# Two cross attentions written anew inside a two-layer perceiver block

## The chip, the cores and the metric

One of the eight cores of a Trainium2 chip runs the whole program. The metric is the device time of one execution, in microseconds. The core has five engines with an instruction order of their own: TensorE (PE, matrix products), VectorE (DVE), ScalarE (ACT), GpSimd (POOL) and SyncE (SP, which issues the DMAs here). They wait for one another by semaphores only. SBUF is the working memory of 128 partitions; PSUM has eight banks of 128 x 512 fp32 elements, into which TensorE writes.

## The reference

The program is two layers of cross attention, self attention or retention, and a mixture of experts, each on a layer norm and added to `x`. Only the two cross attentions are touched. With batch 4, 128 queries, 2048 keys, width 128, 16 heads of 8:

```
q, k, v = split_heads(layernorm(x) @ wq + bq), split_heads(ctx @ wk + bk), split_heads(ctx @ wv + bv)
logits  = q . k / sqrt(8)                       # [4, 16, 128, 2048]
layer 0: attn = softmax(logits + (1 - mask) * -1e9) * group_prob ; out = (attn . v) @ wo + bo
layer 1: attn = softmax(logits)                                  ; out =  attn . v
x = x + out
```

`mask` and `group_prob` are [4, 128, 2048], alike for all heads. All inputs and the output are fp32. The context `ctx` [4, 2048, 128] is the same in both layers.

## The kernel before

`cross_attention(layer, w, masked)` (L502) is called twice, with `masked` for layer 0 only. Each engine has a program of its own inside `nc.Block()`; a block ends with a meeting of all engines. Constants are made in a block of their own (L104), then `layer_norm` (L160) runs in a block, then the attention.

The keys of a batch come in four groups of 512 (`GK`). To prepare a group, its context rows are loaded, turned on TensorE (`turn`, L709) and copied by ScalarE to `ctxT`; `keys_step` (L730) makes the keys of all heads. A key is held as the sum of two fp16 parts: ScalarE writes the high part `k1` (L909), VectorE the rest `k2` (L1024) and the largest absolute key (L1027). SP stores both to DRAM per half batch and loads them back four times, so that `kstack` has, in each row of partitions, `k1, k1, k2, k2` for 32 dimensions, that is four heads (`store_keys`, `stack`, L591 to L614). `values_step` (L743) makes the values, which VectorE copies with their bias to `v` (L1035). In layer 0 a group's `group_prob` is turned too, to `gpT` (L759, L915), and the mask is counted per key into a bias of the exponential (`key_bias`).

A unit is a chunk of 128 keys times half of the heads (eight). There are 32 units a batch, 128 a layer. Per unit, TensorE makes the scores (`score`, L777: two products, 128 rows by 512 columns of fp16, the queries of four heads side by side in `q_blocks`, with zeros where a row belongs to another head), ScalarE the exponentials of 1024 columns (L946, `e_ring`), in layer 0 VectorE multiplies them by `gpT` (L1053, `g_ring`), and TensorE adds up values and, in layer 0, the sums of the exponentials (`mix`, L788): eight fp32 products whose 32 stationary columns go to one of four column groups of bank 4, and four more with a constant of ones to bank 5. In layer 1 the ones stand in the 9th column of the values. An fp32 product shows as two instructions. GpSimd copies the values of each chunk into `v_ring`, where each head has 32 columns, eight of them used (L684).

Order: the four groups of batch 0 are prepared first; then the loop goes over the units, with scores two units ahead of the values (`eight_units`, L814), and behind the units 2, 5 and 7 of each group a step of the preparation of the same group of the next batch. At the end of a batch ScalarE (layer 0) or VectorE (layer 1) copies the banks of values and sums, and TensorE waits for that before it clears them (L867). The sums are turned to reciprocals over 512 columns (L1076, L1160), and after the loop a second block (L1171) finishes the last batch and multiplies by `wo` (in layer 1 by an identity), in rows padded from 8 to 32.

Beside it a check of the range runs (`range_check`, L1092); if it finds the data unfit, `general_attention` (L204) computes the layer anew. Its blocks are there in both kernels and are skipped by a branch.

Of the kernel before, what the change touches and what calls it, by code (L numbers as in the profile page):

```python
# [12 lines left out]
AX_X = mybir.AxisListType.X  # L13

# [29 lines left out]
def perceiver_kernel(nc, A, out):  # L44
# [18 lines left out]
    with ExitStack() as ctx:  # L63
# [19 lines left out]
        quarter_rows = sb("quarter_rows", [P, 4])  # L83
# [3 lines left out]
        spread_den = sb("spread_den", [P, P])  # L87
# [11 lines left out]
        ident_dram = nc.dram_tensor("ident_scratch", [P, P], F32).ap()  # L99
        k_dram = nc.dram_tensor("k_scratch", [2, P, S2], F16).ap()  # L100
        ident_ready, ident_stored = sem("ident_ready"), sem("ident_stored")


        with nc.Block() as block:  # L104
            @block.sync
            def _(sp):
                sp.dma_start(x[:], A["x"].rearrange("b t d -> t b d")).then_inc(x_moved, 16)
                sp.wait_ge(ident_ready, 1)
                sp.dma_start(ident_dram, ident[:]).then_inc(ident_stored, 16)
                sp.wait_ge(ident_stored, 16)  # L110

            @block.vector
            def _(dve):
                chain = Chain(dve, const_ready)
                chain(nc.vector.memset(minus_half[:], -0.5))
                chain(nc.vector.memset(zero_bf[:], 0.0))
                chain(nc.vector.memset(ones32[:], 1.0))
                chain(nc.vector.memset(ones_bf[:], 1.0))

                dve.wait_ge(head_rows_ready, 1)  # L120
                chain(nc.vector.tensor_reduce(quarter_rows[:], head_rows[:].rearrange("p (g j) -> p j g", g=4), AX_X,
                                              ALU.add))

            @block.gpsimd
            def _(pool):
                chain = Chain(pool, pool_const_ready)
                chain(nc.gpsimd.memset(ident[:], 0.0))
                chain(nc.gpsimd.affine_select(out=ident[:], in_=ident[:], compare_op=ALU.not_equal, fill=1.0,
                                              base=0, pattern=[[-1, P]], channel_multiplier=1))
                nc.gpsimd.engine_nop().then_inc(ident_ready, 1)  # L130
                chain(nc.gpsimd.tensor_copy(ident_bf[:], ident[:]))

                chain(nc.gpsimd.memset(upper[:], 1.0))
                chain(nc.gpsimd.affine_select(out=upper[:], in_=upper[:], compare_op=ALU.is_ge, fill=0.0,
                                              base=0, pattern=[[1, P]], channel_multiplier=-1))
                chain(nc.gpsimd.tensor_scalar(neg_upper[:], upper[:], -1.0, None, ALU.mult))

                chain(nc.gpsimd.memset(future_bf[:], 0.0))
                chain(nc.gpsimd.affine_select(out=future_bf[:], in_=future_bf[:], compare_op=ALU.is_ge, fill=BIG_NEG,
                                              base=0, pattern=[[-1, P]], channel_multiplier=1))  # L140

                chain(nc.gpsimd.memset(head_rows[:], 1.0))
# [15 lines left out]
        norms = []  # L158

        def layer_norm(load):  # L160

            k = len(norms)
            norms.append(k)
            with nc.Block() as block:
# [6 lines left out]
                def _(dve):  # L171
                    dve.wait_ge(x_moved, 16)
                    for b in range(B):
                        nc.vector.bn_stats(bn[:, b, :], x[:, b, :]).then_inc(ln_stats, 1)
# [1795 lines left out]
```

## Time and profile before

| | us |
|---|---|
| median of 3 runs (lowest, highest) | 874.87 (873.79, 876.13) |
| the profiled execution | 875.58 |
| its span, first to last instruction | 873.9 |
| busy: PE, DVE, ACT, POOL | 720.3, 380.0, 413.3, 92.3 |
| granted clock of TensorE, mean | 0.873 |

Busy time is the sum of an engine's instructions; weight loads of TensorE (PEld) are counted apart and run beside its products. A timeline row gives the start, the duration and the number of instructions merged into it; the distance of two starts says more on TensorE than the durations, whose ends are modelled. Times are counted from the start of the span. The granted clock is a share of 2.4 GHz; its lower level is 0.50.

### The profile page before, as it was taken

The numbers are of one execution on the slowest core, as the hardware profiler recorded it, in microseconds if no ns is written. First come the engines' busy times: TensorE is split into PE (matmuls) and PEld (weight loads), VectorE is DVE, ScalarE is ACT, GpSimd is POOL, SyncE is SP. The second block draws the span as 40 slices with busy tenths as digits, with TensorE's granted clock in tenths as the row PEclk, the third lists the DMA queues.
The fourth block names the chain that finished last, engine by engine and source line by source line (L and its number), as shares of the span: only waits on it lengthen the run. The fifth ranks groups of instructions, "written<-read, shape, count | busy, mean of one in ns | idle before, by whom it ended". The sixth has DMA issues, their size and how long they took to land. (4 is left out here: it accounts for less than half of the span.)

```text
span 873.9 us, 18795 instructions
## 1 busy us (share of the span) xinstructions
PE 720.3 (82%) x7412; PEld 413.9 (47%) x7412; DVE 380.0 (43%) x608; ACT 413.3 (47%) x511; POOL 92.3 (11%) x165
## 2 busy tenths in 40 slices
PE   3689999999999727970899998679999999825398
PEld 2445545545544414660566555445454544413265
DVE  2367877977978912231400045421214140333134
ACT  1356777766767305410110122358888888602121
POOL 3102311212123000000000000101010101000000
PEclk9789999999999959995755599699999999966599
DMA  5453342331310032207000000363333232000400
GB/s 168 131 124 109 98 101 95 97 87 62 90 45 1 2 109 96 97 1 172 1 0 1 0 1 1 91 144 98 98 92 81 63 82 51 1 16 0 145 1 12
DMA packets 53158, 58.15 MB, mean 67 GB/s; under 512 B 9032, under 2 KB 35552, under 8 KB 52576
## 3 DMA queue, kind: packets, MB, share of 16 engines
q1 hardware_dynamic: 53088, 57.17, 24.2%
q8 instruction: 50, 0.82, 0.4%
q14 instruction: 20, 0.16, 0.1%
HBM read 46.34 MB, written 10.81 MB: 65 GB/s over the span
## 5 line engine op out<-in xcount | busy, mean ns | idle before, releaser
L1053 DVE TENSOR_TENSOR xa_g_ring<-xa_e_ring,xa_gpT 128x1024 f32<-128x1024 f32 x128 | 158.1, 1242 | 48.4 <-ACT xa_e_ring L946 46.0
L946 ACT ACTIVATE xa_e_ring<-banks,xa_key_bias 128x1024 f32<-128x1024 f32 x128 | 142.5, 1114 | 40.3 <-PE banks L782 39.4
L782 PE MATMUL banks<-xa_q_blocks,xa_kstack 128*128 128x512 f16 x512 | 155.1, 386 | 4.6 <-issue 2.6
L946 ACT ACTIVATE xa_e_ring<-banks 128x1024 f32<-128x1024 f32 x128 | 129.4, 1021 | 19.8 <-PE banks L782 14.5
L684 POOL COPY xa_v_ring<-xa_v 128x128 f32 x128 | 69.1, 541 | 382.6 <-PE banks L801 194.9
L796 PE MATMUL banks<-xa_g_ring,xa_v_ring 128*32 128x128 f32 x2048 | 83.3, 280 | 5.8 <-DVE xa_g_ring L1053 4.5
L796 PE MATMUL banks<-xa_e_ring,xa_v_ring 128*32 128x128 f32 x2048 | 82.3, 279 | 0.0
L801 PE MATMUL banks<-xa_e_ring,ones 128*32 128x256 f32 x1024 | 79.8, 381 | 0.0
L796 PEld LDWEIGHTS banks<-xa_g_ring,xa_v_ring 128*32 128x32 f32 x2048 | 49.1, 109 | 60.7 <-issue 53.1
L796 PEld LDWEIGHTS banks<-xa_e_ring,xa_v_ring 128*32 128x32 f32 x2048 | 48.2, 109 | 53.4 <-issue 50.5
L782 PEld LDWEIGHTS banks<-xa_q_blocks,xa_kstack 128*128 (+1 forms) x512 | 35.5, 98 | 75.4 <-issue 70.1
L1024 DVE SCALAR_TENSOR_TENSOR xa_k<-banks,xa_bk,xa_k 128x512 f32 (+1 forms) x32 | 24.0, 751 | 84.7 <-ACT xa_k L909 84.5
L194 PE MATMUL banks<-ident,xn 128*128 128x128 f32 x24 | 7.5, 467 | 48.8 <-DVE xn L182 48.8
L200 ACT ACTIVATE xT<-banks 128x512 f32<-128x512 f32 x6 | 3.6, 597 | 84.5 <-PE banks L194 84.5
L733 PE MATMUL banks<-xa_ctxT,xa_wk 128*128 128x512 f32 x64 | 38.8, 690 | 5.2 <-ACT xa_ctxT L904 3.2
L751 PE MATMUL banks<-xa_wv,xa_ctxT 128*128 128x128 f32 x256 | 40.3, 306 | 1.9 <-DVE xa_key_bias L1011 1.9
L751 PEld LDWEIGHTS banks<-xa_wv,xa_ctxT 128*128 128x128 f32 x256 | 35.0, 212 | 9.8 <-issue 7.8
L1035 DVE TENSOR_TENSOR xa_v<-banks,xa_bv 128x512 f32 (+1 forms) x32 | 22.0, 688 | 36.0 <-PE banks L751 36.0
L904 ACT ACTIVATE xa_ctxT<-banks 128x512 f32<-128x512 f32 x32 | 19.1, 598 | 38.3 <-PE banks L717 22.0
L1659 PE MATMUL banks<-ident,ffn_w 128*128 128x128 f32 x96 | 36.3, 480 | 0.8 <-DVE ffn_b2T L1694 0.8
L909 ACT ACTIVATE xa_k<-banks,xa_bk 128x512 f16<-128x512 f32 x32 | 22.0, 686 | 28.0 <-PE banks L733 28.0
L717 PE MATMUL banks<-ident,xa_ctx_rows 128*128 128x128 f32 x128 | 24.0, 317 | 11.1 <-DMA xa_ctx_rows<-in_ctx_dram 11.1
(282 smaller groups left out, 855.4 us busy)
## 6 DMA issues: line engine op xcount, KB each, us to landing
xa_kstack<-k_scratch SPq DMA_DIRECT2D x64, 256.0 KB, 5.4
xa_ctx_rows<-in_ctx_dram SPq DMA_DIRECT2D x32, 256.0 KB, 3.5
k_scratch<-xa_k SPq DMA_DIRECT2D x32, 256.0 KB, 2.3
xa_mask_i<-in_mask_BxSxS_ik_dram SPq DMA_DIRECT2D x4, 1024.0 KB, 6.0
xa_gp<-in_fside_BxSxS_dram SPq DMA_DIRECT2D x16, 256.0 KB, 3.4
ret_lam_scratch<-ret_lam SPq DMA_DIRECT2D x4, 512.0 KB, 4.0
ret_lamw<-ret_lam_scratch SPq DMA_DIRECT2D x4, 512.0 KB, 5.0
ffn_w<-in_L_ffn_W_dram SPq DMA_DIRECT2D x1, 1024.0 KB
```

Of the source, the lines that this page charges most:

```text
L684: nc.gpsimd.tensor_copy(v_ring[:, c % 2, :, 0:DH], v[:, b % 2, bass.ds(CPG * g + c, 1), :].rearrange("p a (h d) -> p (a h) d", h=H)).then_ ...
L717: last = nc.tensor.transpose(rows_bank(m)[:, c * P:(c + 1) * P], ctx_rows[:, c, :], ident[:])
L733: nc.tensor.matmul(bank[6][:], wk[:], ctxT[:], start=True, stop=True).then_inc(k_summed, 1)
L751: last = nc.tensor.matmul(bank[7][:, c * P:(c + 1) * P], ctxT[:, c * P:(c + 1) * P], wv[:], start=True, stop=True)
L782: last = nc.tensor.matmul(bank[r][:], cols(kstack[:, b % 2, r, :], c, P), q_blocks[:, b % 2, r, :, :].rearrange("p j t -> p (j t)"), start ...
L796: last = nc.tensor.matmul(bank[4][32 * c:32 * c + 32, r * P:(r + 1) * P], v_ring[:, k // 2, 4 * r + c, :], pv_in[:, k, 4 * rr + c, :], sta ...
L801: last = nc.tensor.matmul(bank[5][32 * c:32 * c + 32, 2 * hf * P:(2 * hf + 2) * P], ones32[:], e_ring[:, k, :, :].rearrange("p (r c) t -> ...
L909: nc.scalar.activation(cols(k1, g, GK), bank[6][:], ACT.Identity, bias=bk[:]).then_inc(k1_out, 1)
L946: nc.scalar.activation(e_ring[:, k, :, :].rearrange("p (r c) t -> p r (c t)", r=2), banks[:, 2 * (k % 2):2 * (k % 2) + 2, :], ACT.Exp, bia ...
L1024: nc.vector.scalar_tensor_tensor(out=cols(k2, g, GK), in0=bank[6][:], scalar=bk[:], in1=cols(k1, g, GK), op0=ALU.add, op1=ALU.subtract).th ...
L1053: nc.vector.tensor_tensor(g_ring[:, k, :, :], e_ring[:, k, :, :], bcast(weights, 1, 8), ALU.mult).then_inc(weighted_out, 1)
L1659: nc.tensor.matmul(ps, rows, ident[:], start=True, stop=False)
```

## The change

Both attentions become one block each, and their loops are written out in full.

- Scores: `kstack` holds the four copies in every fourth partition, so that 64 partitions hold two heads. `score` makes four products of 64 rows and 256 columns; the two halves of `kstack` go to two banks. `q_pairs` holds the queries of two heads side by side, joined by VectorE from a high part, a low part and signs.
- Keys: stored and loaded back per group of 512, four slots, two groups ahead of use (`AHEAD = 2`). Only two groups are prepared before the loop; 14 in it.
- Values: VectorE writes them in rows of 9 (`v`), TensorE takes 8 (layer 0) or 9 columns of them straight from there; GpSimd copies nothing. In layer 0 the sums are made with `den_col`, nine columns of which the last is one, into the same bank as the values. The bank is 4 or 5, by batch.
- Context: `ctxT` holds all 8192 columns of the turned context from layer 0 on; layer 1 loads and turns none.
- The end of a batch: the bank is copied, turned, divided by 16 columns of sums; in layer 0 turned again and multiplied by `wo`; kept in `att`. `x` is added once at the end.
- Constants and the layer norm stand inside the attention's block; loads are sent in another order.

```diff
+        ctxT = sb("ctxT", [P, B * S2])
+        AHEAD = 2
+        SLOTS = 4
-                kstack = sb("kstack", [P, 2, RT, S2], F16)
-                v_ring = sb("v_ring", [P, 2, H, 32])
+                kstack = sb("kstack", [P, SLOTS, RT, GK], F16)
+                v = sb("v", [P, SLOTS, CPG, H, DH + 1])
...
+                        def stack_keys(m):
+                            sp.wait_ge(k2_out, t["k2_out"] + m + 1)
                             for i, part in enumerate((k1, k2)):
+                                sp.dma_start(k_dram[m, i], part[:, m % 2, :]).then_inc(k_stored, 16)
+                            sp.wait_ge(k_stored, t["k_stored"] + 32 * (m + 1))
+                            if m >= SLOTS:
+                                sp.wait_ge(scores_out, t["scores_out"] + UPG * (m - SLOTS + 1))
+                            if m >= 2:
+                                sp.wait_ge(scores_out, t["scores_out"] + UPG * (m - 2) + 1)
+                            for g in range(4):
+                                sp.dma_start(kstack[g::4, m % SLOTS, :, :],
+                                             k_dram[m, g // 2].rearrange("(r p) s -> p r s", r=RT)).then_inc(stack_in[m % 2], 16)
...
+                        for m in range(2, N_GROUPS):
+                            stack_keys(m)
+                            if masked and m + 2 < N_GROUPS:
+                                load_rows(m + 2)
+                                load_sides(m + 2)
...
+                        def score(n):
...
                             for rr in range(2):
                                 r = 2 * hf + rr
-                                last = nc.tensor.matmul(
-                                    bank[r][:], cols(kstack[:, b % 2, r, :], c, P),
-                                    q_blocks[:, b % 2, r, :, :].rearrange("p j t -> p (j t)"), start=True,
-                                    stop=True)
+                                for i in range(2):
+                                    rows = slice(64 * i, 64 * i + 64)
+                                    last = nc.tensor.matmul(
+                                        bank[2 * hf + i][:, 256 * rr:256 * rr + 256],
+                                        kstack[rows, m % SLOTS, r, chunk * P:(chunk + 1) * P],
+                                        q_pairs[rows, n // NU % 2, r, :, :].rearrange("p j t -> p (j t)"), start=True,
+                                        stop=True)
...
+                            if masked:
+                                pe.wait_ge(exp_out, t["exp_out"] + n + 1)
+                                for c in range(4):
+                                    nc.tensor.matmul(acc[32 * c:32 * c + DH + 1, 2 * hf * P:(2 * hf + 2) * P],
+                                                     den_col[:], e_ring[:, k, c // 2, :, c % 2, :],
+                                                     start=False, stop=False, skip_group_check=True)
+                                pe.wait_ge(weighted_out, t["weighted_out"] + n + 1)
...
                                 for c in range(4):
-                                    last = nc.tensor.matmul(bank[4][32 * c:32 * c + 32, r * P:(r + 1) * P],
-                                                            v_ring[:, k // 2, 4 * r + c, :], pv_in[:, k, 4 * rr + c, :],
-                                                            start=False, stop=False, skip_group_check=True)
+                                    last = nc.tensor.matmul(acc[32 * c:32 * c + wide, r * P:(r + 1) * P],
+                                                            v[:, m % SLOTS, chunk, 4 * r + c, 0:wide],
+                                                            pv_in[:, k, c // 2, rr, c % 2, :], start=False, stop=False,
+                                                            skip_group_check=True)
...
+                        def queries_copy(b, ps):
...
+                            nc.scalar.activation(q_hi[:], ps4, ACT.Copy).then_inc(q_copied, 1)
+                            for i in range(2):
+                                nc.scalar.activation(q_low[:, i, :, :], ps4, ACT.Copy,
+                                                     scale=low_rows[:, i:i + 1]).then_inc(q_copied, 1)
...
+                        def queries_join(b):
...
+                            for i in range(2):
+                                nc.vector.scalar_tensor_tensor(
+                                    out=q_pairs[:, b % 2, :, i, :], in0=q_hi[:], scalar=hi_sign[:, i:i + 1],
+                                    in1=q_low[:, i, :, :], op0=ALU.mult, op1=ALU.add).then_inc(q_pairs_out, 1)
...
+                        def attended(b):
+                            dve.wait_ge(out_turned, t["out_turned"] + TURNS * b + 1)
+                            heads = bank[6].rearrange("p (h i) -> p h i", h=H)
+                            nc.vector.reciprocal(rden[:], heads[:, :, DH]).then_inc(rden_out, 1)
...
+                        for n in range(N_GROUPS):
+                            m, b = n + AHEAD, n // GPB
+                            for u in range(UPG):
+                                if UPG * n + u + 2 < UPG * N_GROUPS:
+                                    score(UPG * n + u + 2)
+                                mix(UPG * n + u)
+                                if m < N_GROUPS:
+                                    if u == 0 and masked:
...
+                                        turn(m, bank[6], (v_out, t["v_out"] + m))
...
+                                    if u == 2:
+                                        keys_step(m, bank[7], (gpT_out, t["gpT_out"] + m) if masked else (k2_out, t["k2_out"] + m))
...
+                                    if u == 4:
...
+                                        values_step(m, bank[6], None if masked else (v_out, t["v_out"] + m))
+                                    if u == 6 and masked:
+                                        sides_step(m, bank[7], (k2_out, t["k2_out"] + m + 1))
```

ScalarE and VectorE follow the same order of units: ScalarE's copies stand behind the exponentials of units 0 (`ctxT`), 1 (queries, in one group of each batch), 2 (keys) and 6 (sides), VectorE's pieces behind the weights of units 2 (key rest), 4 (values) and 5 (key maximum).

## Rows read from the trace of the kernel before

**Rows 1.** Stretches: us; busy us of each engine; granted clock, DMA share, GB/s.

```profile
0.00:47.80 47.80, 23.67 (x108) 16.99 (x109) 14.27 (x37) 12.00 (x19) 10.18 (x24) 0.83 0.54 159
47.80:299.70 251.90, 241.57 (x3621) 123.14 (x3618) 201.47 (x213) 173.80 (x186) 54.54 (x64) 0.99 0.29 75
299.70:309.00 9.30, 4.80 (x36) 4.23 (x32) 6.12 (x6) 0.00 (x0) 0.00 (x0) 0.87 0.00 1
440.00:490.00 50.00, 50.00 (x139) 34.51 (x140) 0.00 (x0) 5.37 (x9) 0.00 (x0) 0.50 0.00 0
545.10:576.10 31.00, 18.58 (x76) 13.44 (x77) 13.75 (x31) 8.65 (x14) 3.09 (x6) 0.72 0.44 116
576.10:762.40 186.30, 178.40 (x2501) 87.66 (x2499) 46.84 (x67) 153.15 (x169) 18.18 (x62) 1.00 0.29 75
762.40:774.40 12.00, 5.85 (x34) 4.76 (x34) 5.39 (x4) 0.00 (x0) 0.00 (x0) 0.78 0.00 0
```

**Rows 2.** Timeline of TensorE in layer 0's loop: start, us, line, count.

```profile
64.59 0.61 PE L782 MATMUL banks<-xa_q_blocks,xa_kstack 128*128 128x512 f16 x2
65.13 0.65 PE L796 MATMUL banks<-xa_g_ring,xa_v_ring 128*32 128x128 f32 x16
65.59 0.61 PE L801 MATMUL banks<-xa_e_ring,ones 128*32 128x256 f32 x8
66.14 0.66 PE L717 MATMUL banks<-ident,xa_ctx_rows 128*128 128x128 f32 x4
66.63 0.59 PE L782 MATMUL banks<-xa_q_blocks,xa_kstack 128*128 128x512 f16 x2
...
71.25 1.12 PE L733 MATMUL banks<-xa_ctxT,xa_wk 128*128 128x512 f32 x2
72.21 0.59 PE L782 MATMUL banks<-xa_q_blocks,xa_kstack 128*128 128x512 f16 x2
...
86.50 1.13 PE L733 MATMUL banks<-xa_ctxT,xa_wk 128*128 128x512 f32 x2
```

**Rows 3.** Timeline of TensorE in layer 1's loop.

```profile
641.22 1.13 PE L733 MATMUL banks<-xa_ctxT,xa_wk 128*128 128x512 f32 x2
...
643.29 0.60 PE L782 MATMUL banks<-xa_q_blocks,xa_kstack 128*128 128x512 f16 x2
...
644.40 0.61 PE L782 MATMUL banks<-xa_q_blocks,xa_kstack 128*128 128x512 f16 x2
...
652.53 1.13 PE L733 MATMUL banks<-xa_ctxT,xa_wk 128*128 128x512 f32 x2
```

**Rows 4.** Groups of instructions: busy us, mean ns; idle time before and releasers.

```profile
L1053 DVE TENSOR_TENSOR xa_g_ring<-xa_e_ring,xa_gpT 128x1024 f32<-128x1024 f32 x128 | 158.1, 1242 | 48.4 <-ACT xa_e_ring L946 46.0
...
L946 ACT ACTIVATE xa_e_ring<-banks,xa_key_bias 128x1024 f32<-128x1024 f32 x128 | 142.5, 1114 | 40.3 <-PE banks L782 39.4 <-issue 0.5
L946 ACT ACTIVATE xa_e_ring<-banks 128x1024 f32<-128x1024 f32 x128 | 129.4, 1021 | 19.8 <-PE banks L782 14.5
...
L796 PEld LDWEIGHTS banks<-xa_g_ring,xa_v_ring 128*32 128x32 f32 x2048 | 49.1, 109 | 60.7 <-issue 53.1 <-POOL xa_v_ring L684 6.8 <-DVE xa_g_ring L1053 0.8
...
L909 ACT ACTIVATE xa_k<-banks,xa_bk 128x512 f16<-128x512 f32 x32 | 22.0, 686 | 28.0 <-PE banks L733 28.0
```

**Rows 5.** DMA issues: count, KB each, median us from issue to landing.

```profile
xa_kstack<-k_scratch SPq DMA_DIRECT2D x64, 256.0 KB, 5.4
xa_ctx_rows<-in_ctx_dram SPq DMA_DIRECT2D x32, 256.0 KB, 3.5
k_scratch<-xa_k SPq DMA_DIRECT2D x32, 256.0 KB, 2.3
```

**Rows 6.** Timeline: TensorE ahead of each loop, and SP's issues of the stack.

```profile
17.75 2.08 PE L733 MATMUL banks<-xa_ctxT,xa_wk 128*128 128x512 f32 x2 [0.75 <-ACT xa_ctxT L904]
...
551.93 2.07 PE L843 MATMUL banks<-xa_wq,xT 128*128 128x128 f32 x8 [2.52 <-DMA xa_bv<-in_L_xattn_bv_dram]
...
649.89 1.88 SPq L614 DMA_DIRECT2D xa_kstack<-k_scratch  x4
```

More of the change, by code:

```diff
@@ L516, in cross_attention @@
             SCALE = DH ** -0.5
-            W0 = 16 * NW * layer
+            norm = len(norms)
+            norms.append(norm)
             with ExitStack() as c2:
@@ L691, in cross_attention @@
[L691 to L700 removed]
+                        if masked:
+                            identity_pool(pool)
+                        layer_norm_pool(pool, norm)
@@ L775, in queries, with masks_step @@
                             last.then_inc(q_turned, 1)
-                        def score(b, n, c, hf):
-                            pe.wait_ge(exp_out, n - 1 + EXP_AHEAD)
+                        def masks_step(b, ps):
+                            pe.wait_ge(mask_bf_out, t["mask_bf_out"] + b + 1)
+                            for c in range(NCH):
+                                last = nc.tensor.matmul(ps[:, 2 * c:2 * c + 2], mask_bf[:, c * P:(c + 1) * P],
+                                                        ones_bf[:], start=True, stop=True)
+                            last.then_inc(keys_counted, 1)
@@ L841, in _ @@
-                        pe.wait_ge(w_in, W0 + 16 * NW)
+                                pe.wait_ge(v_out, t["v_out"] + N_GROUPS)
+                                for b in range(B):
+                                    last = nc.tensor.transpose(bank[6][:, b * P:(b + 1) * P], q_rows[:, b, :], ident[:])
+                                last.then_inc(range_turned, 1)
+                            if u == 4:
+                                pe.wait_ge(k2_out, t["k2_out"] + N_GROUPS)
+                                if masked:
+                                    pe.wait_ge(gpT_out, t["gpT_out"] + N_GROUPS)
+                                pe.wait_ge(head_rows_ready, 1)
+                                pe.wait_ge(limits_out, t["limits_out"] + 1)
+                                nc.tensor.matmul(bank[7][0:H, :], head_rows[:], q_bound[:], start=True,
+                                                 stop=True).then_inc(range_turned, 1)
@@ new lines, in _ @@
+                        if masked:
+                            pe.wait_ge(pool_const_ready, 2)
+                            turn(0, bank[6])
+                        pe.wait_ge(wk_in, t["wk_in"] + 32)
+                        keys_step(0, bank[7])
+                        pe.wait_ge(wv_in, t["wv_in"] + 32)
+                        values_step(0, bank[4])
+                        if masked:
+                            sides_step(0, bank[5])
+                        layer_norm_pe(pe, norm)
+                        if masked:
+                            turn(1, bank[6])
@@ new lines, in _ @@
+                        act.wait_ge(wk_in, t["wk_in"] + 32)
+                        if masked:
+                            rows_copy(0, bank[6])
+                        keys_copy(0, bank[7])
+                        if masked:
+                            sides_copy(0, bank[5])
+                        layer_norm_act(act, norm)
+                        if masked:
+                            rows_copy(1, bank[6])
+                        keys_copy(1, bank[7])
+                        act.wait_ge(low_rows_ready, 3)
```

1097 lines of the change are left out of this document (521 added, 576 removed).

## Prediction

> **What bounds the kernel now.** I read the stretches first [rows 1]. The program has two loops over the keys, one for each cross attention: 47.8 to 299.7 us (layer 0, masked) and 576.1 to 762.4 (layer 1). In both TensorE is busy 96% of the time, at the full clock level (0.99 and 1.00 granted), while VectorE is at 80% and 25% and ScalarE at 69% and 82%. So TensorE sets the pace of both, with the other two not far behind in one layer each. Before each loop there is a stretch in which nothing but the preparation of the first keys happens (47.8 us from the launch, 31.0 us from 545.1), with the clock between its two levels and TensorE busy for only half of it; behind each loop stands a tail of 9.3 and 12.0 us. All of these lie on the path: 538 of the 873.9 us. The other three stages of each layer are not touched.
>
> Inside the loop of layer 0 the TensorE timeline [rows 2] shows a unit (a 128-key chunk times 8 heads) as three steps by their starts: scores 0.54 us, weighted values 0.46, sums of the exponentials 0.55; 1.55 us together. A group (512 keys, eight units and the preparation of another group) goes from 71.25 to 86.50: 15.25 us. In layer 1 [rows 3] the unit is 1.11 us and the group 11.31 (641.22 to 652.53). Check: 12 groups with preparation and 4 without are 12 x 15.25 + 4 x 8 x 1.55 = 232.6 of 251.9 us in layer 0, and 12 x 11.31 + 4 x 8 x 1.11 = 171.2 of 186.3 in layer 1. The 19.3 and 15.1 left are the batch changes and the range check.
>
> **Part 1: scores in 64-row halves.** Before, two fp16 products of 128 rows and 512 columns make a unit's scores. After, four of 64 rows and 256 columns, in pairs that use the upper and the lower half of the array and write two banks. If the halves of a pair run side by side, the array passes 512 columns a unit in place of 1024. Today's 1024 columns take 0.54; a column a cycle at the full level of 2.4 GHz would be 0.427, so 0.11 is on top. I keep that and halve the rest: 0.32 a unit, 0.213 less. No row shows row halves side by side. The nearest does so for columns: the key product needs 0.96 us for 2 x 512 fp32 columns (71.25 to 72.21 in [rows 2]), 0.94 ns a column, and the 16 products of 128 columns of the value step would need 1.92 us one after another; they take 0.46, so the four column groups run together. That row's side I take. Ends: 0 gained, if the halves follow one another; and a loss, if four loads of 0.11 [rows 4] and four products of 0.107 came one by one, 0.98 a unit, 112 us in 256 units. No row has a load standing in the open beside such steps, so that end weighs little.
>
> The Trainium skill speaks against it: "TensorE: Matmul & The Clock Gate", Part 3, says that a weight load overlaps a running product only where it goes to other rows of the array. The second pair's loads go to the rows of the first pair, so by this they wait: 0.11 of load and 0.107 of product, twice, 0.43 and the 0.11, 0.54 a unit, no gain. In the trace the 16 loads of the value step, all of full height and 109 ns each [rows 4], would be 1.7 us one by one and stand inside the 0.46. So I give the rule only a part of one rival's chance.
>
> **Part 2: values not staged, sums in the same bank.** Same number of columns (8 x 128 and 4 x 256), only 8 or 9 stationary columns in place of 32. I cost it at the 0.46 and 0.55 as they are, though loads get shorter; hidden under the products now, they give nothing back. GpSimd's copies go; it was off the path. The bank of sums is used in turn by two batches, so the stop of TensorE at a batch change for the copies of both banks goes.
>
> **Part 3: layer 1 keeps the turned context.** The turn (0.49 us, 66.14 to 66.63) and ScalarE's copy leave each prepared group, as do the 16 loads of 256 KB.
>
> **Part 4: preparation two groups ahead.** The loop now prepares 14 groups of 16, before 12; the two others come before the loop, where four did. The loop gets longer by 2 preparations and the start shorter. The keys go to DRAM and back per 512: stores of 128 KB (2.3 us for 256 KB), then four loads (5.4 us for 256 KB) [rows 5], with 2.8 us of issue on SP's queue (four take 1.88, six so 2.8) [rows 6]. Keys of group n+2 are ready some 4 us into group n, so they land at about 4 + 2.3 + 2.8 + 5.4 = 14.5 us; they are wanted two groups on less two units, at 24 us in layer 0 and 16 in layer 1. SP waits for the stores in its order, and behind it stand the loads of rows and sides for two groups later, which have a group's time. TensorE's new wait for the stack stands ahead of a group's first scores, with all later products behind it and ScalarE's exponentials waiting for them. Hidden; with 1.5 us to spare in layer 1, a landing twice as slow would cost 4 us a group.
>
> **The loops.** Layer 0: group 15.25 - 8 x 0.213 = 13.55. VectorE has 8 x 1.242 for the weights [rows 4] and three pieces of preparation of 512 columns (key rest, values, key maximum), by the copy's row about 0.69 each, 12.0 us; ScalarE 8 x 1.114 and three such copies, 11.0. Both fit under 13.55, in order, with two units of lead; VectorE at 89% will stop TensorE now and then, 3 us in all. 14 x 13.55 + 2 x 8 x 1.33 = 211; extras: turns of queries, numerators, mask counts, three to four pieces like the 0.49 per batch change, and the range check: 11 (19.3 now, less its stops; ends 8 and 19). With the stalls 225 us, 27 less.
> Layer 1: TensorE 11.31 - 0.49 - 8 x 0.213 = 9.12, unit 0.90. ScalarE: 8 x 1.021 + 0.69 = 8.86, so where no preparation stands ScalarE is the bound and where it stands TensorE is; I take 9.2. The last two groups go by ScalarE, 8.3. 14 x 9.2 + 2 x 8.3 = 145.4; three copies of queries and one of the numerators on ScalarE per batch change, 4 x 0.69 x 3 = 8.3, the check 1.5: 155 us, 31 less.
>
> **The starts.** Layer 0: two bounds. By transfers: rows land at 0.8 + 3.5, turn 1.0, copy 0.69, keys 2.08 at the lower level [rows 5, 6], copy and rest 0.69 each: 9.5; store 2.3, issues 2.8, load 5.4: 20. By TensorE's list (two turns, keys, values and sides, norm, query product, queries, mask counts), some 8 us at the full level and 16 at the lower, behind 4.3, and then three copies and two joins of the queries (3.6), with waits between: 24 to 31. I take 25.5. Layer 1 has no rows to wait for but biases: TensorE's first product today waits for them to 551.93, 6.8 us into the stretch [rows 6]; the one that counts is now sent two issues earlier, so about 6: 6 + 0.69 + 2.3 + 2.8 + 5.4 = 17 by transfers, 6 + 12 + 3.6 = 22 by the list; I take 19.5. Gains 22 and 11.5.
>
> **The tails.** The division is now by 16 columns and on few rows; the reciprocal of 512 columns, the extra block and the padded output product go; turns of the numerators (0.5 to 1.0) come. 5.5 and 5.0 us (ends 3.5 and today's): gains 4 and 7.
>
> **Sum.** 27 + 31 + 22 + 11.5 + 4 + 7 = 102.5. The profiled execution took 875.58 us, its span 873.9; so 773, and by the median of the runs, 874.87, 772.
>
> **Rivals.** (a) The halves give nothing: one after the other, or the loads wait. The score step stays at 0.54, layer 0's loop takes 14 x 15.25 + 2 x 12.4 + 14 = 252, layer 1's 14 x 10.82 + 2 x 8.9 + 5 = 174: 46 us more, 818. For: no row of such halves. Against: the column groups. (b) The engines in a row: VectorE's 2.1 us of preparation in layer 0 and ScalarE's 0.69 in layer 1 come on top of TensorE's group in place of beside it: 14 x 2.1 + 14 x 0.69 = 39, 811. For: VectorE at 89% and only two units of lead. Against: today's 80% cost hardly a wait inside the groups. (c) The other side: the clock. Between 440 and 490 us TensorE is busy without a gap and still granted 0.50, in the transposes and 16-row products of the first feed-forward stage (L1659, L1660) [rows 1]; so a busy engine doesn't hold the upper level by that alone. After the change the products have 8 or 9 stationary columns where 32 were, and in layer 1 TensorE waits for ScalarE. If layer 1's loop fell to the lower level, its group would be 8 x 1.8 + 3.8 = 18.2 in place of 9.2: 14 x 9 + 12 = 138 us more, 910. If both loops fell, about 350 more; the change turns to a loss once some 30% of the loops run at 0.50. Against: layer 0's loop keeps 0.99 with 4% idle time, and the moving columns of the values and sums are as many.
>
> **Chances.** Forecast 0.72 (own range 752 to 794, from the ends of starts, extras and tails), (a) 0.12, (b) 0.08, (c) 0.06, still shorter 0.02. Range 752 to 822, which takes in (a) and (b). Within 0.3% of now, about what can't be told from no change, 0.01; slower 0.06; faster 0.93.
>
> **What would show it.** Score to value step 0.32 in both loops (0.53: rival a); groups of 13.5 and 9.2 us between key products; ScalarE near 95% in layer 1's loop and VectorE near 90% in layer 0's; first scores at 25 us and 19 us behind layer 1's norm; granted clock 1.00 in both loops (0.50: rival c); no TensorE wait for the key stack. I am wrong if the score step stays over 0.5 us, or if a wait for the stack or the weights appears at each group.

## The result and the profile after

The changed kernel takes 767.35 us (median of 5 runs, 766.09 to 772.48) against 874.87 (873.79 to 876.78): ratio 0.8773, 95% interval 0.8749 to 0.8797. The forecast was 772, range 752 to 822. The profiled execution took 772.48 us with a span of 770.7, so the steps below are compared with the forecast's 773 for the profiled execution. It was the slowest of the five runs; against the median the forecast is 4.7 us too long.

First the stretches, cut as in [rows 1] (start, loop and tail of layer 0, then of layer 1; the columns are the same):

```profile
0.00:22.30 22.30, 11.64 (x70) 9.24 (x72) 9.91 (x37) 7.29 (x11) 5.89 (x17) 0.94 0.59 191
22.30:256.85 234.55, 228.98 (x3932) 122.06 (x3932) 194.84 (x214) 170.55 (x186) 7.85 (x3) 0.98 0.31 95
256.85:262.20 5.35, 1.45 (x8) 0.85 (x7) 1.52 (x4) 0.87 (x2) 0.00 (x0) 1.00 0.00 0
498.87:515.20 16.33, 8.88 (x36) 6.07 (x37) 8.84 (x24) 5.00 (x7) 1.51 (x2) 0.78 0.30 94
515.20:668.10 152.90, 151.65 (x2737) 79.79 (x2737) 38.71 (x71) 136.06 (x155) 0.00 (x0) 0.98 0.25 77
668.10:671.60 3.50, 0.63 (x4) 0.42 (x4) 1.21 (x3) 0.60 (x1) 0.00 (x0) 1.00 0.00 0
```

The two attentions took 538.3 us of the path before and take 434.9 now: 103.4 less, and the profiled execution is 103.1 shorter. So all of the gain lies where the change is. TensorE is busy 98% and 99% of the two loops, still at the full clock level (0.98 granted in both): it sets the pace as before. VectorE is at 83% in layer 0's loop and ScalarE at 89% in layer 1's; the forecast had near 90% and near 95%.

Next, TensorE's timeline in the loop of layer 0 (start, us, line, count), which answers to [rows 2]. L749 is the scores, L770 the sums, L781 the weighted values, L683 the keys:

```profile
44.13 0.39 PE L749 MATMUL banks<-xa_q_pairs,xa_kstack 64*128 64x256 f16 x4
44.45 0.62 PE L770 MATMUL banks<-xa_e_ring,den_col 128*9 128x256 f32 x8
44.88 0.62 PE L781 MATMUL banks<-xa_g_ring,xa_v 128*8 128x128 f32 x16
45.44 1.12 PE L683 MATMUL banks<-ctxT,xa_wk 128*128 128x512 f32 x2
46.49 0.39 PE L749 MATMUL banks<-xa_q_pairs,xa_kstack 64*128 64x256 f16 x4
```

By the starts: scores 0.32 us (before 0.54), sums 0.44, values 0.55; the unit takes 1.31 where it took 1.55. The key product before this one starts at 31.63, so a group is 13.81 us (15.25 before). Both are groups without a piece of a batch change; later groups, which have such pieces, take 14.39 to 15.10.

The same in layer 1, for [rows 3]. Here the unit has no sums of its own:

```profile
521.88 1.12 PE L683 MATMUL banks<-ctxT,xa_wk 128*128 128x512 f32 x2
...
527.55 0.39 PE L749 MATMUL banks<-xa_q_pairs,xa_kstack 64*128 64x256 f16 x4
527.87 0.62 PE L781 MATMUL banks<-xa_e_ring,xa_v 128*9 128x128 f32 x16
528.43 0.39 PE L749 MATMUL banks<-xa_q_pairs,xa_kstack 64*128 64x256 f16 x4
...
531.06 1.12 PE L683 MATMUL banks<-ctxT,xa_wk 128*128 128x512 f32 x2
```

Unit 0.88 (1.11 before), group 9.18 (11.31). The groups and DMA issues that answer to [rows 4] and [rows 5]:

```profile
L749 PEld LDWEIGHTS banks<-xa_q_pairs,xa_kstack 64*128 64x128 f16 x1024 | 29.9, 95 | 74.6 <-issue 42.8 <-ACT xa_e_ring L953 27.5
L953 ACT ACTIVATE xa_e_ring<-banks 128x1024 f32<-128x1024 f32 x128 | 122.0, 1035 | 11.1 <-PE banks L749 11.0
```

```profile
xa_kstack<-xa_k_scratch SPq DMA_DIRECT2D x128, 128.0 KB, 2.7
xa_k_scratch<-xa_k SPq DMA_DIRECT2D x64, 128.0 KB, 1.8
```

No row of TensorE in either loop waits for the stack. Two stretches in the loop of layer 0 are not at that pace, its beginning and the range check at its end:

```profile
22.28 1.04 PE L749 MATMUL banks<-xa_q_pairs,xa_kstack 64*128 64x256 f16 x8 [3.01 <-DVE xa_q_pairs L1036]
24.19 0.61 PE L749 MATMUL banks<-xa_q_pairs,xa_kstack 64*128 64x256 f16 x4 [0.87 <-ACT xa_e_ring L953]
24.73 0.61 PE L763 MATMUL banks<-ident_bf,zero_bf 128*128 128x512 bf16 x1
25.27 1.04 PE L770 MATMUL banks<-xa_e_ring,den_col 128*9 128x256 f32 x8
26.09 1.08 PE L781 MATMUL banks<-xa_g_ring,xa_v 128*8 128x128 f32 x16
...
31.63 1.12 PE L683 MATMUL banks<-ctxT,xa_wk 128*128 128x512 f32 x2
...
237.49 0.62 PE L770 MATMUL banks<-xa_e_ring,den_col 128*9 128x256 f32 x8
239.83 0.62 PE L781 MATMUL banks<-xa_g_ring,xa_v 128*8 128x128 f32 x16 [1.72 <-DVE xa_g_ring L1074]
```

At 25.27 the sums take 0.82 us to the next start, later 0.44: the granted clock is 0.50, the lower level, from 22.3 to 30.0, behind a wait of 3.01. From 22.28 to 31.63 there are 5 score steps, the clearing of the bank, three times sums and values and a turn, which at the later pace would be 5.5 us; it took 9.35.

### The profile page after: what moved, and what is told of

The parts are those of the page before. It is cut to its first block and busy times, and to the rows that moved or that the text cites. A ratio compares the mean times of both kernels' runs of the same rounds, so it can differ in the third digit from the quotient of the medians.

```text
span 770.7 us, 18231 instructions
## 1 busy us (share of the span) xinstructions
PE 651.6 (85%) x7828; PEld 382.7 (50%) x7828; DVE 347.3 (45%) x602; ACT 386.0 (50%) x485; POOL 21.6 (3%) x31
## 5 line engine op out<-in xcount | busy, mean ns | idle before, releaser
L749 PE MATMUL banks<-xa_q_pairs,xa_kstack 64*128 64x256 f16 x1024 | 101.9, 279 | 8.1 <-DVE xa_q_pairs L1036 6.4
L781 PE MATMUL banks<-xa_g_ring,xa_v 128*8 128x128 f32 x2048 | 80.1, 274 | 3.6 <-DVE xa_g_ring L1074 3.5
L781 PE MATMUL banks<-xa_e_ring,xa_v 128*9 128x128 f32 x2048 | 80.8, 276 | 0.3 <-ACT xa_e_ring L953 0.3
L770 PE MATMUL banks<-xa_e_ring,den_col 128*9 128x256 f32 x1024 | 80.2, 385 | 0.0
L781 PEld LDWEIGHTS banks<-xa_g_ring,xa_v 128*8 128x8 f32 x2048 | 55.5, 91 | 33.6 <-DVE xa_g_ring L1074 7.9
L749 PEld LDWEIGHTS banks<-xa_q_pairs,xa_kstack 64*128 64x128 f16 x1024 | 29.9, 95 | 74.6 <-issue 42.8
L781 PEld LDWEIGHTS banks<-xa_e_ring,xa_v 128*9 128x9 f32 x2048 | 43.5, 90 | 28.2 <-issue 25.1
L683 PE MATMUL banks<-ctxT,xa_wk 128*128 128x512 f32 x64 | 38.7, 688 | 7.0 <-DMA xa_bk<-in_L_xattn_bk_dram 4.2
L690 PE MATMUL banks<-xa_wv,ctxT 128*128 128x128 f32 x256 | 38.5, 296 | 0.0
L690 PEld LDWEIGHTS banks<-xa_wv,ctxT 128*128 128x128 f32 x256 | 32.8, 200 | 8.4 <-issue 7.1
L770 PEld LDWEIGHTS banks<-xa_e_ring,den_col 128*9 128x9 f32 x1024 | 15.5, 89 | 27.0 <-issue 22.6
```

The lines of the kernel that those rows point to most:

```text
L683: nc.tensor.matmul(ps[:], wk[:], ctxT[:, m * GK:(m + 1) * GK], start=True, stop=True).then_inc(k_summed, 1)
L690: last = nc.tensor.matmul(ps[:, c * P:(c + 1) * P], ctxT[:, m * GK + c * P:m * GK + (c + 1) * P], wv[:], start=True, stop=True)
L749: last = nc.tensor.matmul(bank[2 * hf + i][:, 256 * rr:256 * rr + 256], kstack[rows, m % SLOTS, r, chunk * P:(chunk + 1) * P], q_pairs[row ...
L770: nc.tensor.matmul(acc[32 * c:32 * c + DH + 1, 2 * hf * P:(2 * hf + 2) * P], den_col[:], e_ring[:, k, c // 2, :, c % 2, :], start=False, s ...
L781: last = nc.tensor.matmul(acc[32 * c:32 * c + wide, r * P:(r + 1) * P], v[:, m % SLOTS, chunk, 4 * r + c, 0:wide], pv_in[:, k, c // 2, rr, ...
```

## The experiments

Every run is set beside runs of the kernel before on the same chip, and its ratio is to those.

**Do the row halves run side by side?** All four score products on the upper half:

```diff
-                                    rows = slice(64 * i, 64 * i + 64)
+                                    rows = slice(0, 64)
```

> Starts from the changed kernel. All four score products of a unit take the upper 64 rows of the keys and queries, in place of two the upper and two the lower ones (so the scores of half of the heads are those of the other half). Same loads, columns and banks. Theory (the halves run side by side): now nothing can, so four times 0.107 us and 0.107 on top, 0.53 a unit where 0.32 stood; 0.213 more in 256 units, 54 us, about 821 us. Rival (the halves never ran side by side, the short 64-row product is cheap by itself): 0.32 stays, 767. Second rival (rows of the same half also make the weight loads wait, as the Trainium skill, "TensorE: Matmul & The Clock Gate", Part 3, has it): three loads of about 0.1 more in the open, 0.8 to 0.9 a unit, about 900.

825.7 us, ratio 0.9434 (0.9382 to 0.9486). Layer 0's timeline:

```profile
94.96 0.61 PE L749 MATMUL banks<-xa_q_pairs,xa_kstack 64*128 64x256 f16 x4
95.49 0.62 PE L770 MATMUL banks<-xa_e_ring,den_col 128*9 128x256 f32 x8
95.93 0.62 PE L781 MATMUL banks<-xa_g_ring,xa_v 128*8 128x128 f32 x16
```

The score step is 0.53 to 0.54, as before the change: four times 0.107 and 0.107 on top. So the whole gain of part 1 is the two halves running at the same time. (Half of the heads get the scores of the other half in this run; the work is the same.) The loads now all go to rows that are in use; they took 96 ns each and added nothing. The Trainium skill ("TensorE: Matmul & The Clock Gate", Part 3) has a load overlap only with products on other rows; by that the step would be some 0.82, an estimate from the 0.53 and three loads of 0.096 in the open. The trace does not agree.

**Does the order matter?** Upper, upper, lower, lower:

```diff
-                            for rr in range(2):
-                                r = 2 * hf + rr
-                                for i in range(2):
+                            for i in range(2):
+                                for rr in range(2):
+                                    r = 2 * hf + rr
```

> Starts from the changed kernel. The four score products in the order upper, upper, lower, lower in place of upper, lower, upper, lower; nothing else. Theory (TensorE issues in order, and only a neighbour of the other half can run beside a product): the first waits alone, the second and third go together, the fourth alone: 3 x 0.107 + 0.107 = 0.43 a unit in place of 0.32, 0.107 more in 256 units, 27 us, about 794. Rival (each half has a queue of its own): 0.32 stays, 767. Rival (loads behind a product of the same half stand in the open): 0.5 or more, 815 and above.

767.34 us, ratio 0.8779 (0.8735 to 0.8823). My theory was wrong:

```profile
94.82 0.40 PE L749 MATMUL banks<-xa_q_pairs,xa_kstack 64*128 64x256 f16 x4
95.15 0.62 PE L770 MATMUL banks<-xa_e_ring,den_col 128*9 128x256 f32 x8
```

The step stays at 0.33. A product for the lower half does not wait for two earlier ones of the upper half.

**What is the 0.107 on top?** The forecast kept it without a cause. One more product of zeros between sums and values in layer 0, of full shape (`tiny_full`) or with the 32 columns of its neighbours (`tiny_cols`):

```diff
+                                # tiny_full
+                                nc.tensor.matmul(acc[:, 0:16], zero_bf[:], ident_bf[:, 0:16], start=False, stop=False,
+                                                 skip_group_check=True)
+                                # tiny_cols, in its place
+                                nc.tensor.matmul(acc[0:32, 0:16], zero_bf[:, 0:32], ident_bf[:, 0:16], start=False,
+                                                 stop=False, skip_group_check=True)
                                 pe.wait_ge(weighted_out, t["weighted_out"] + n + 1)
```

> Starts from the changed kernel. In layer 0, between a unit's sums and its weighted values, one more product of zeros, 128 rows by 128 stationary columns in bf16 and 16 moving columns (0.007 us at a column a cycle). Theory (0.107 us passes whenever the shape of the tile in the array changes, rows by columns: twice a unit now, from scores to sums and from values to scores): two changes more, 0.21 to 0.22 a unit, 128 units, 28 us, about 795. Rival (the 0.107 is a cost of the score step or of the end of the values): nothing but the product, 0.01 to 0.05 a unit, 768 to 774.

> As the run with the full-height product of zeros, but with 32 stationary columns in place of 128, so that it has the shape of the sums and values around it and only its type is another (bf16 between fp32). Theory (a change of shape costs): 0.01 to 0.03 a unit, 768 to 771 us. Rival (a change between fp32 and a 16-bit type costs): two such changes, 0.21 a unit, about 795.

793.41 us, ratio 0.9083 (0.9030 to 0.9136), and 769.84, ratio 0.8787 (0.8742 to 0.8832): 26 us more than the changed kernel and 2.5 us, which its interval does not tell from nothing. The full shape first, then the narrow one:

```profile
94.70 0.62 PE L770 MATMUL banks<-xa_e_ring,den_col 128*9 128x256 f32 x8
95.25 0.18 PE L773 MATMUL banks<-ident_bf,zero_bf 128*128 128x16 bf16 x1
95.36 0.62 PE L783 MATMUL banks<-xa_g_ring,xa_v 128*8 128x128 f32 x16
```

```profile
94.55 0.62 PE L770 MATMUL banks<-xa_e_ring,den_col 128*9 128x256 f32 x8
94.99 0.17 PE L773 MATMUL banks<-ident_bf,zero_bf 128*32 128x16 bf16 x1
95.00 0.62 PE L783 MATMUL banks<-xa_g_ring,xa_v 128*8 128x128 f32 x16
```

Sums 0.55 in place of 0.44, and 0.11 for a product of 16 columns; with the narrow one 0.44 and 0.01. The type of the data changes in both, the tile's shape only in the first. The tile's shape is the rows by stationary columns that a product takes of the array: 64x128 for scores, 128x32 for sums and values, 128x128 for keys and turns. So about 0.107 us passes whenever the shape changes, and a unit has two such changes in 1.31 us. The Trainium skill ("TensorEngine Tiling (Array Packing)", Tiling Modes) says that such a change drains TensorE, that is, empties it of running products; it gives no price, the rows do. What the 0.107 us consists of no run shows. The loads of the changed kernel leave a rival open:

```profile
44.12 0.11 PEld L749 LDWEIGHTS banks<-xa_q_pairs,xa_kstack 64*128 64x128 f16 x4 [0.22 <-issue]
...
44.67 0.54 PEld L781 LDWEIGHTS banks<-xa_g_ring,xa_v 128*8 128x8 f32 x16
```

Between sums and values, of one shape, the loads of the values start 0.21 us ahead of the step (44.88). At the change to the scores they start with it (44.13). So the 0.107 can be the emptying, or the first load standing in the open (95 ns in the mean).

**Fewer changes of shape.** Two units at a time, so that two units share the changes:

```diff
-                                if UPG * n + u + 2 < UPG * N_GROUPS:
-                                    score(UPG * n + u + 2)
-                                mix(UPG * n + u)
+                                now = UPG * n + u
+                                if u % 2 == 0 and now + 2 < UPG * N_GROUPS:
+                                    score(now + 2)
+                                    score(now + 3)
+                                if u % 2 == 1:
+                                    for step in (sums, values):      # the two parts of mix
+                                        step(now - 1)
+                                        step(now)
```

> Starts from the changed kernel. TensorE takes two units at a time: scores of n+2 and n+3, then the sums of n and n+1, then the weighted values of n and n+1; the other engines keep their order. Theory (each change of the tile's shape costs 0.107 us, and a unit has two): two units now have two changes together in place of four, 0.107 a unit less. Layer 0: group 13.81 - 0.86 = 12.95, loop 13 to 14 us shorter. Layer 1: TensorE's group 9.18 - 0.86 = 8.3, close to ScalarE's own (eight times 0.88 to 0.935 and a copy of 0.69: 7.7 to 8.2), so 6 to 13 us shorter. Together 741 to 749. Rival (the lead in the rings: scores of n+3 now stand ahead of the values of n and must wait for the exponentials of n+1, so ScalarE and VectorE run with less lead): the waits eat it, 765 to 790. Rival (the 0.107 has to do with the values or the scores themselves, not with the change): 767.

771.93 us, ratio 0.8824 (0.8799 to 0.8849): no gain, and yet the first step holds. Layer 0, where VectorE's mask bias comes late, then layer 1:

```profile
29.09 1.13 PE L683 MATMUL banks<-ctxT,xa_wk 128*128 128x512 f32 x2
...
41.99 1.13 PE L683 MATMUL banks<-ctxT,xa_wk 128*128 128x512 f32 x2
...
68.14 0.66 PE L675 MATMUL banks<-ident,xa_ctx_rows 128*128 128x128 f32 x4 [1.26 <-DVE xa_key_bias L1054]
...
123.32 0.61 PE L749 MATMUL banks<-xa_q_pairs,xa_kstack 64*128 64x256 f16 x8
125.19 0.66 PE L675 MATMUL banks<-ident,xa_ctx_rows 128*128 128x128 f32 x4 [1.26 <-DVE xa_key_bias L1054]
125.78 1.68 PE L769 MATMUL banks<-xa_e_ring,den_col 128*9 128x256 f32 x16
127.21 1.95 PE L786 MATMUL banks<-xa_g_ring,xa_v 128*8 128x128 f32 x32
129.09 0.78 PE L749 MATMUL banks<-xa_q_pairs,xa_kstack 64*128 64x256 f16 x8
...
600.83 0.39 PE L749 MATMUL banks<-xa_q_pairs,xa_kstack 64*128 64x256 f16 x4
601.73 0.39 PE L749 MATMUL banks<-xa_q_pairs,xa_kstack 64*128 64x256 f16 x4 [0.50 <-ACT xa_e_ring L963]
```

The group of layer 0 is 12.90 (12.95 was worked out), and that attention ends 9.3 us earlier (its last addition to `x` starts at 252.26, was 261.52). The products and their loads are the same, only their order is another, so the price hangs on the order. Layer 1's block takes 181.8 us in place of 172.0: the second score of a pair now often waits for the exponentials of the unit just before it, mostly 0.4 to 0.5 us (36 waits, 17.3 us in all). Both theory and first rival were right, one in each layer, and they cancel.

The next run keeps pairs in layer 0 only and puts VectorE's biases ahead of the weights of their unit:

```diff
+                                if m < N_GROUPS and u == 7 and masked:
+                                    if n % GPB == 2:
+                                        key_biases(b + 1, bank[6])
+                                    if n % GPB == 0 and b:
+                                        output_add(b - 1)
                                 if masked and UPG * n + u + 2 < UPG * N_GROUPS:
                                     weigh(UPG * n + u + 2)
```

> Starts from the run with two units at a time. That order now holds in layer 0 only; layer 1 goes unit by unit again. And VectorE makes the mask's bias and the output's bias ahead of the weights of that unit, not behind them, since TensorE's next turn waits for them. In the run before, layer 0 ended 9.3 us earlier than in the changed kernel and layer 1 took 9.8 us longer; inside layer 0 TensorE waited 5.4 us for these two and its clock fell behind the longest such wait. Theory (a change of shape costs 0.107 us, and the loss was the lead in layer 1 and VectorE's order in layer 0): layer 1 back at 172 us for the block, layer 0 shorter by 9.3 and most of 5.4: 752 to 757. Rival (VectorE is the next bound in layer 0, with eight weights and three pieces of 0.7, 11.6 us a group, and waits come back elsewhere): 758 to 762. Rival (what was gained in layer 0 was not the changes of shape): 767.

755.67 us (754.25 to 757.0), ratio 0.8628 (0.8598 to 0.8657): 12 us under the changed kernel, whose interval begins at 0.8749. Layer 0 ends at 247.49, 14.0 us earlier; layer 1 takes 171.7. The group with the mask counts is 15.27 us (112.13 to 127.40). In the run before the same group took 17.26, with the lower clock level in it, and its like without that 15.63; in the changed kernel it took 15.10. So this group gains nothing yet: TensorE still waits 0.59 in it for weights. This, and the same with the transposes below, are the fastest versions of the study.

**The beginning of the loops.** Work for TensorE while it waits for the queries:

```diff
+                        for _ in range(20):
+                            nc.tensor.transpose(bank[0][:, 0:P], ident[:], ident[:])
                         pe.wait_ge(q_copied, t["q_copied"] + 3)
```

> Starts from the changed kernel. While TensorE waits for the queries ahead of each loop (3.0 and 3.4 us), it makes 20 transposes of the identity into an unused bank, whose result nobody reads; nothing else. Theory (the first units of both loops run at the lower clock level because TensorE stood idle before; there the score step takes 0.54 and the sums 0.82 us where 0.32 and 0.44 come later): with work in the wait the loops begin at the full level, 2 to 3 us less in each, 761 to 763. Rival (the level has nothing to do with that wait, or the transposes run into the first scores): 766 to 769. What layer 1 did in its first 6.65 us, up to the key product, should take 4.3.

> The two edits together: two units at a time in layer 0 with VectorE's order changed, and transposes in the wait ahead of both loops. Theory: their gains add up, 747 to 752. Rival (the gain at the start is given back because VectorE or ScalarE then sets the first units): as the run with the new order alone.

767.99 us, ratio 0.8771 (0.8740 to 0.8801), and 755.44, ratio 0.8635 (0.8601 to 0.8669). In the profile of the first, the beginning of layer 0 is at the full level (1.00 granted from 21.6 to 28.3):

```profile
21.62 0.61 PE L749 MATMUL banks<-xa_q_pairs,xa_kstack 64*128 64x256 f16 x8 [0.83 <-DVE xa_q_pairs L1038]
...
23.96 0.62 PE L770 MATMUL banks<-xa_e_ring,den_col 128*9 128x256 f32 x8
24.55 0.62 PE L781 MATMUL banks<-xa_g_ring,xa_v 128*8 128x128 f32 x16
...
28.31 1.12 PE L683 MATMUL banks<-ctxT,xa_wk 128*128 128x512 f32 x2
```

First score to key product is 6.69 us in place of 9.35. In layer 1 it is 5.96 in place of 6.65 (4.3 was expected), with the lower level from the first values on (0.98 a step, later 0.55). In this profile layer 0 ends 2.6 us earlier than in the changed kernel (258.95 for 261.52) and layer 1 takes 0.6 less, but the medians show no gain. The untouched stage between the two attentions took 233.4 to 239.8 us in the profiles of this study, so 3 us can be lost in it; whether the gain is real stays open. With pairs the lower level only comes later: the first score is at 21.68, and the sums of a pair that start at 25.41 take 1.59 us where 0.87 is usual (0.52 granted from 25.4 to 28.9). Layer 0 then ends at 247.29, against 247.49 without the transposes: nothing gained.

**The other parts.** Layer 1 with rows, turns and copies of its own; wider values and sums; each stack load twice (the cuts are shortened, the names of the runs stand in the comments):

```diff
-                                    if u == 0 and masked:
-                                        rows_copy(m, bank[6])
+                                    if u == 0:                          # turn_again; load_rows and turn alike
+                                        rows_copy(m, bank[6])
-                            wide = DH if masked else DH + 1
+                            wide = 32                                   # wide32; the sums alike
+                                sp.dma_start(kspare[g::4, m % 2, :, :],     # stack2x, behind each load of kstack
+                                             k_dram[m, g // 2].rearrange("(r p) s -> p r s", r=RT)).then_inc(stack_in[m % 2], 16)
```

> Starts from the changed kernel. Layer 1 loads the context rows, turns them on TensorE and copies them with ScalarE once more for each group, as layer 0 does, in place of taking the kept ones. Theory (TensorE sets the group of layer 1, ScalarE stands just below it): a turn with its change of shape, 0.59 us, on top of 9.18, 14 times, 8.3 us, and 2 to 3 us in the stretch ahead of the loop for rows, turn and copy: 777 to 779. Rival (ScalarE is the bound there as well, so its copy of 0.60 comes on top): 14 x 1.2 + 3 = 20 us, 787. Rival (hidden): 767.

> Starts from the changed kernel. The values and the sums take 32 stationary columns (the further columns are those of the next heads, whose rows nobody reads) in place of 8 or 9. Theory (the step is paid by moving columns and by changes of shape; weight loads are hidden): steps of 0.44 and 0.55 as before, 766 to 769. Rival (the loads are paid: 91 ns now, 109 with 32 columns before, 24 a unit in layer 0 and 16 in layer 1): 0.43 and 0.29 a unit more, about 860. Rival (fewer columns in use were what kept or lowered the granted clock): another clock than 0.98 in the loops.

> Starts from the changed kernel. Each of the four loads of a group's keys is followed by a second one like it into a spare tile, and a group's first scores wait for all eight. Theory (the landing has more than 5 us to spare in both loops): the loops stay as they are; only the stretch ahead of them moves, by SP's 2.6 us of issue and the landing behind it: layer 0's first score from 22.3 to 23 to 25, layer 1's by 0 to 2; 768 to 772. Rival (the landing was just in time): 4 us or more in each group, 850 and above.

`turn_again`: 779.95 us, ratio 0.8907 (0.8876 to 0.8938), just above the theory's 777 to 779. Layer 1's groups become 9.76 us:

```profile
564.67 1.12 PE L690 MATMUL banks<-ctxT,xa_wk 128*128 128x512 f32 x2
...
574.43 1.13 PE L690 MATMUL banks<-ctxT,xa_wk 128*128 128x512 f32 x2
```

That is 0.58 more, the turn with its change of shape; ScalarE's copy is hidden. The block takes 182.7 us, 10.6 more.

`wide32`: 777.56 us (772.63 to 779.46), ratio 0.8877 (0.8835 to 0.8918), more than the 766 to 769 expected. The sums' step is 0.46 (0.44) and the groups are 13.97 and 9.34 us (0.16 more each, 0.02 a unit); the loads took 108 to 110 ns and the clock is no lower (0.99 in both loops). 28 groups make 4.5 us. The rest of the 10 does not show in the attentions: in the profile, 5.0 longer than that of the changed kernel, where both began sooner, they take 1.8 us more in all, and the untouched stage between them 2.4 (239.8 for 237.4). Its cause is open. So columns cost a little in the steps, not nothing.

`stack2x`: 773.26 us, ratio 0.8832 (0.8802 to 0.8862), 1 us above the theory's range. The first score of layer 0 now waits for the stack (23.20), and in layer 1 some groups do:

```profile
573.62 0.39 PE L752 MATMUL banks<-xa_q_pairs,xa_kstack 64*128 64x256 f16 x4 [0.83 <-DMA xa_kspare<-xa_k_scratch]
...
631.88 0.39 PE L752 MATMUL banks<-xa_q_pairs,xa_kstack 64*128 64x256 f16 x4 [0.92 <-DMA xa_kspare<-xa_k_scratch]
```

Four waits, 2.5 us in all. Twice the loads only just come late, so the landing is hidden, with about the length of one more set of loads to spare in layer 1 and more in layer 0.

## Why the prediction was right

Point by point, forecast and trace, in us:

| step | forecast | trace |
|---|---|---|
| score step; units | 0.32; 1.33, 0.90 | 0.32; 1.31, 0.88 |
| groups | 13.55, 9.2 | 13.81, 9.18 |
| first score of layer 0 | 25.5 | 22.30 |
| loop of layer 0 | 225 | 234.55 |
| tail of layer 0 | 5.5 | 5.35 |
| first score of layer 1, into its block | 19.5 | 16.33 |
| loop of layer 1 | 155 | 152.90 |
| tail of layer 1 | 5.0 | 3.50 |
| sum | 435.5 | 434.93 |

- **Part 1 was right in mechanism and size.** The halves run side by side; `one_half` takes that away and gives back 58 us. Rival (a) and the rule on loads that I had given part of its chance are excluded by the step of 0.32 and by that run.
- **The sum is closer than its terms, and that is luck.** Layer 0's loop was missed by 9.6 us, and starts, tails and layer 1's loop by 10 the other way (3.2, 3.2, 1.6, 2.1). The terms that failed in the loop: (1) the group, 0.26 too short, 14 times, 3.6 us. I took the preparation at its old steps; but behind scores of 64 rows a product of full shape has a change of shape on both sides (keys 1.06 for 0.96, turn 0.58 for 0.49). (2) The beginning, 3.9 us: a wait of 0.87 for the first exponentials and the lower clock level. I had costed the first units like all others. (3) The batch changes take 3.6 each (four groups of 14.39, 15.10, 14.71 and 14.67 for 13.81), 10.9, which is all that I gave to them and the range check together; the check costs 5.2 more (34.8 us from the last key product, 222.05, to the end of the loop, for 29.6 of other steps), 2.65 of it TensorE's waits of 1.72 and 0.93 for weights that stand behind it in VectorE's order. I had 3 us for such stalls, but spread over the groups, where there are hardly any.
- **The starts** were shorter since preparation overlaps better than a list one after another: layer 0 by transfers 20, by the list 24 to 31, in fact 22.3, with the joins of the queries last. Layer 1's 16.3 lies even under the 17 by transfers, whose landing I had at 5.4.
- **Part 2** at nothing: nearly. 32 columns cost 0.02 a unit (`wide32`), so the narrow ones gave some 4 to 5 us in 256 units, in the unit's 1.31 for 1.33.
- **Part 3**: the turn was taken at 0.49, as it was before; beside scores of 64 rows it is worth 0.58 a group (`turn_again`); layer 1's group still came out as forecast, because keys and values cost 0.2 more than before, for the same reason as in (1), and the eight units 0.02 less each.
- **Part 4** hidden, as forecast. Landings of 2.7 us for 128 KB, where I had taken the 5.4 of 256 KB, and `stack2x` shows the margin.
- **Rival (b)** is excluded for the groups: 13.81 is TensorE's own steps one after another (8 x 1.31 and 3.3 of preparation). **Rival (c)** is excluded: clock 0.98 in both loops, and 0.99 with 32 columns.
- **ScalarE was taken too long.** I gave each exponential of layer 1 the 1.021 us of its record, and so had ScalarE as the bound where no preparation stands. Six in a row take 5.61, 0.935 each:

```profile
526.22 5.61 ACT L953 ACTIVATE xa_e_ring<-banks 128x1024 f32<-128x1024 f32 x6 [0.66 <-PE banks L749]
```

So the records of neighbours overlap, and behind the first units TensorE waits for ScalarE only once in that loop, 0.27 us at its end. The 9.2 of a group was TensorE's in the forecast too and holds; the 8.3 each for the last two groups, by ScalarE, was too long, for the unit is 0.88 there as well, 7.0 for eight.

## What to carry to other kernels

Count the changes of tile shape on TensorE's list, at 0.107 us each here, beside columns; order the work so that products of one shape follow one another, but only where the engines behind it have a lead to spend: alone it gave 9.3 us in layer 0 (14.0 with VectorE's order changed as well) and cost 9.8 in layer 1. Split a contraction that has room into row halves, if TensorE is the bound; here they wrote different banks, and whether they must was not tried. And check a sum term by term: this one was right to 0.6 us with errors of 10 us on either side in it.

## What the runs showed of the hardware

- Two 64-row halves run at the same time, whatever the order of issue (0.32 against 0.33 us), and loads to rows in use stay hidden (96 ns each, nothing in the step).
- A change of the tile's shape costs 0.107 us; a change from fp32 to bf16 in the same shape 0.01.
- In the run with pairs a wait of 1.26 us of TensorE at 125.19 was followed by a granted clock of 0.50 to 0.59 for 3.3 us (sums and values 1.43 and 1.88 us for 0.87 and 0.98). But behind waits of the same 1.26 us at 68.14 and 183.86 in that run, and of 1.72 us at 239.83 in the changed kernel, 1.00 was granted. What tells them apart was not settled.
